# A graph attention layer with an expert layer: first norm folded into the projection, second norm on ScalarE, choices by eight-largest and index search

## The chip, the cores and the metric

One NeuronCore of one Trainium2 chip runs the whole program. The metric is the device time of one execution in microseconds (us), the median of three runs. The engines are TensorE (PE; its weight loads PEld), VectorE (DVE), ScalarE (ACT), GpSimd (POOL) and SyncE (SP), which here only issues DMAs.

## The reference

```python
x = x + gnn(layernorm(x), adj, W, a)         # x: 32 graphs x 256 nodes x 128
x = x + ffn(layernorm(x), Wg, bg, W1, b1, W2, b2)

def gnn(x, adj, W, a):
    h = einsum('bnd,od->bno', x, W)
    e = (h @ a_left)[:, :, None] + (h @ a_right)[:, None, :]
    e = where(e > 0, e, 0.2 * e);  e = where(adj == 0, -1e9, e)
    return einsum('bij,bjd->bid', softmax(e), h)

def ffn(x, ...):                             # 8192 tokens, 8 experts, hidden 512
    top_w, top_i = top_k(x @ Wg + bg, 2);  top_w = softmax(top_w)
    return sum over the two chosen experts e of  top_w * (gelu(x @ W1[e] + b1[e]) @ W2[e] + b2[e])
```

`layernorm` subtracts the mean of the 128 features and divides by sqrt(variance + 1e-5), with no learned scale.

## The kernel before

The 8192 tokens are 64 tiles of 128. The program has three stages: attention and routing in 8 batches (four graphs g, each of two tiles t, so BT = 8 tiles), then 71 expert tiles of 256 gathered rows, then a final pass that adds the weighted expert rows to X. Each engine has its own program in one block; all order between engines comes from semaphores, and within an engine the order is the one written in its `batch` function.

A batch goes through three phases, and each engine's `batch(i, j, l)` works on three batches at once: i in scores, j = i - 1 in the attention product and the second norm, l = i - 2 in routing. For batch i:

- DVE computes bn_stats and, in `factors`, bn_aggr and a chain of small operations on 8 or 16 numbers per partition (rstd by Newton steps, then shift = -mean * rstd). Two sets are held, 0 for the first norm and 1 for the second.
- ACT's `normalise` writes xn = X * rstd + shift (8 tiles); PE's `turn_first` transposes it, ACT copies it to xnT; PE's `project` makes h and its product with a_left (129 columns of wT) and, from the replicated wr_rep, the right scores broadcast over all partitions (line 609). ACT's `copy_h` brings h into SBUF.
- DVE's `mask` turns adj into 0 or -1e30 in S, `right_scores` adds the broadcast scores and takes the row maximum, `row_maxima` gives negm. ACT's `add_left` (line 433), DVE's `leaky` (line 848) and ACT's `probs` (line 440) finish the probabilities; PE transposes them, ACT copies them (`turned_probs`), PE multiplies with h (`attend`), DVE adds to X (`residual`).
- The second norm xn2 is written half by DVE (tiles 0 to 3, line 861) and half by ACT (tiles 4 to 7, line 454); in the last batches by DVE alone. PE transposes it (`turn_second`), ACT copies it (`turned_second`), PE makes the router's logits (`route`, line 643).
- Routing: DVE's `first_choice` and `second_choice` each run `choose`: maximum, comparison, product with a ramp, maximum, comparison, five chained operations on 64 numbers, with bn_stats of batch i + 2 set between them. PE's `rank` counts rows in front, `destinations` makes the target rows, `rows` the packed row as two f16 halves.
- POOL's `scatter` writes each token's row to its expert's region in HBM, one indirect DMA (line 368) per tile and choice, sixteen per batch. Between the first eight and the second eight it runs `low_weights` for one expert (line 377, two subtractions on 128 x 512); the first expert's comes ahead of all scatters.

ACT splits each expert's weights into f16 halves: `high_weights` (line 475) and `scaled_weights` (line 483), one expert per batch from batch 1 on. Their scales need the maxima of |W1| and |W2| (DVE, line 923) and an all-reduce on POOL.

The expert stage starts when all scatters have landed (`sp.wait_ge(s_scat[parity], ...)`). These few lines set what the prediction speaks of, PE's order at the start of a batch:

```python
project(i, 0, j is None); project(i, 1, j is None)
turn_second(l, 1, True)
for g in range(G): route(l, g)
for g in range(2, G): attend(j, g, ...)
turn_first(i + 1, 0); project(i, 2, ...); rank(l); project(i, 3, ...); turn_first(i + 1, 1)
```

Of the kernel before, what the change touches and what calls it, by code (L numbers as in the profile page):

```python
# [26 lines left out]
P = 128  # L27
# [8 lines left out]
def graph_moe(nc, x, adj, W, a, Wg, bg, W1, b1, W2, b2, out):  # L36
# [34 lines left out]
    with ExitStack() as ctx:  # L71
# [15 lines left out]
        ramp = sb("ramp", [P, BT, E])  # L87
# [6 lines left out]
        wT = sb("wT", [P, D + 1])  # L94
        wr = sb("wr", [P, 1])
        wr_rep = sb("wr_rep", [P, P])
# [20 lines left out]
        xn = sb("xn", [P, BT, D])  # L117
# [5 lines left out]
        shift = sb("shift", [P, 2, BT])  # L123
        xnT = sb("xnT", [P, G, N])
        xn2T = sb("xn2T", [P, G, N])
        h_sb = sb("h_sb", [P, G, GT, D + 1])
# [10 lines left out]
        tmp = sb("tmp", [P, BT, E])  # L137
        oh1 = sb("oh1", [P, BT, E])
        oh2 = sb("oh2", [P, BT, E])
        picks = sb("picks", [P, BT, E], BF16)  # L140
        picks_before = sb("picks_before", [P, E])
        picks_sum = sb("picks_sum", [P, E])
        picks_before16 = sb("picks_before16", [P, E], BF16)
        m1 = sb("m1", [P, BT])
        m2 = sb("m2", [P, BT])
        f1 = sb("f1", [P, BT])
        f2 = sb("f2", [P, BT])
# [33 lines left out]
        s_x = sem("s_x")  # L181
# [10 lines left out]
        s_xn = sem("s_xn")  # L192
        s_t1 = sem("s_t1")
        s_ts1 = sem("s_ts1")
        s_hr = sem("s_hr")
# [58 lines left out]
        COUNT = MISC[:, 192:192 + E]  # L254

# [12 lines left out]
        def _(sp):  # L268

            def load_x(b):  # L270
                sp.dma_start(X[:, bass.ds(b * BT, BT), :], x_v[:, bass.ds(b * BT, BT), :]).then_inc(s_x, 16)
# [3 lines left out]

            load_x(0)
            for dst, src in ((w_in[:, :], W), (wg[:, :], Wg),
                             (b1_in[0:E * C, :], b1.rearrange("e (c p) -> (e c) p", p=P))):
                sp.dma_start(dst, src).then_inc(s_wl, 16)
            load_adj(0)  # L280
            sp.wait_ge(s_x, 16)
            load_x(1)
            sp.dma_start(w1f[:, :].rearrange("p (e h) -> p e h", e=E), W1.rearrange("e d h -> d e h")
                         ).then_inc(s_w1, 16)
            sp.dma_start(w2f[:, :].rearrange("p (k d) -> p k d", d=D), W2.rearrange("e (c p) d -> p (e c) d", p=P)
                         ).then_inc(s_w2, 16)

            sp.wait_ge(s_const, 2)
            sp.dma_start(rows_d[E * RS:E * RS + SPARE * T, :].rearrange("(h p) r -> p h r", p=P),
                         filler[:, :, :]).then_inc(s_filled, 16)  # L290
            for b in range(1, NB - 1):
                sp.wait_ge(s_x, b * 16 + 16)
                load_x(b + 1)
                sp.wait_ge(s_mask, b * G)
                load_adj(b)
            sp.wait_ge(s_mask, (NB - 1) * G)
            load_adj(NB - 1)
# [43 lines left out]
        def _(pool):  # L341
# [3 lines left out]
            pool.memset(picks_before[:, :], 0.0)  # L345
# [8 lines left out]
            pool.iota(ramp[:, :, :], pattern=[[0, BT], [-1, E]], base=E, channel_multiplier=0,  # L354
# [46 lines left out]
        def _(act):  # L401
# [4 lines left out]
            def normalise(b, q):  # L406

                act.wait_ge(s_rstd, b + 1)
                act.sem_inc(s_aturn, 1)
                for t in range(q * 2 * GT, (q + 1) * 2 * GT):  # L410
                    last = act.activation(xn[:, t, :], X[:, bass.ds(b * BT + t, 1), :], ACT.Identity,
                                          bias=shift[:, 0, t:t + 1], scale=rstd[:, 0, t:t + 1])
                last.then_inc(s_xn, 1)

            def turned_first(i, q):
                act.wait_ge(s_t1, i * Q + (q + 1))
                act.activation(xnT[:, 2 * q:2 * q + 2, :], T_BANK[:, :].rearrange("p (g n) -> p g n", g=2), ACT.Copy
                               ).then_inc(s_ts1, 1)
# [5 lines left out]
            def copy_h(i, g):  # L424
                act.wait_ge(s_hr, i * G + (g + 1))
                act.activation(h_sb[:, g, :, :], HB[g % 2][:, 0:GT * (D + 1)].rearrange("p (t d) -> p t d", t=GT),
                               ACT.Copy).then_inc(s_h, 1)

            def add_left(i):
                act.wait_ge(s_negm, i + 1)  # L430
                for g in range(G):
                    for t in range(g * GT, (g + 1) * GT):
                        last = act.activation(S[:, t, :], S[:, t, :], ACT.Identity,  # L433
                                              bias=h_sb[:, g, t % GT, D:])
# [14 lines left out]
            def second_norm(j):  # L449

                act.wait_ge(s_rstd2, j + 1)
                act.sem_inc(s_aturn, 1)
                for t in range(2 * GT, BT):
                    last = act.activation(xn2[:, t, :], X[:, bass.ds(j * BT + t, 1), :], ACT.Identity,
                                          bias=shift[:, 1, t:t + 1], scale=rstd[:, 1, t:t + 1])
                last.then_inc(s_xn2[1], 1)
# [30 lines left out]
            def batch(i, j, l, more):  # L487


# [10 lines left out]
                if more:  # L500
                    turned_first(i + 1, 0)
# [6 lines left out]
                if more:  # L508
                    turned_first(i + 1, 1)
                if j is not None:  # L510
                    scaled_weights(j)
                if i is not None:
                    add_left(i)
                    if l is not None:
                        second_pack(l)
# [5 lines left out]
                if l is not None and i is None:  # L521
                    second_pack(l)
                if j is not None:
                    if more:
# [622 lines left out]
```

## Time and profile before

| | |
|---|---|
| median of 3 runs | 558.66 us (550.76 to 566.13) |
| profiled execution | 559.08 us, span 557.3 us |
| busy over the span | PE 339.5, PEld 304.7, DVE 427.5, ACT 312.4, POOL 337.5 us |
| 76.20 to 101.90 us (one batch of scatters) | PE 16.52, DVE 23.03, ACT 21.43, POOL 20.00 us busy of 25.70 |
| 127.70 to 153.50 us | PE 16.23, DVE 23.40, ACT 21.64, POOL 19.92 us busy of 25.80 |
| 228.20 to 250.80 us | PE 6.09, DVE 16.31, ACT 4.83, POOL 17.81 us busy of 22.60 |
| 272.40 to 557.30 us (experts and final pass) | PE 201.99, DVE 208.81, ACT 137.40, POOL 178.09 us busy of 284.90 |

The span is one execution as the profiler recorded it. Busy time of an engine excludes waits, branches and the issue of DMAs, so an engine that waits 0.3 us between two short instructions is not busy in between. The stretches end where a batch's first scatter starts. An answer of the timeline gives, for merged neighbours, the start, the time from first start to last end, and how many there are; in square brackets stands idle time before it and what ended that.

### The profile page before, as it was taken

The page shows a single profiled execution, that of the slowest core. Times are in us where ns is not written, and L with a number is a line of the kernel's source. Part 1 is how long each engine was busy: PE and PEld are TensorE (multiplying, and loading weights), DVE is VectorE, ACT ScalarE, POOL GpSimd, SP SyncE. Part 2 cuts the span into 40 slices and gives each one's busy share as a digit, 9 for nine tenths or more (in the row PEclk, how much of TensorE's full clock was granted, in tenths as well). Part 3 has the DMA queues.
Part 4 walks back from the last instruction along what each step waited for, and adds up shares of the span by engine and source line. Part 5 has one row for each costly group of instructions (what it writes and reads, how often), then busy time and mean ns, then how long its engine had stood idle before and what let it go on. Part 6 is the DMA issues. An engine that isn't in the chain of part 4 may idle for free.

```text
span 557.3 us, 12318 instructions
## 1 busy us (share of the span) xinstructions
PE 339.5 (61%) x3465; PEld 304.7 (55%) x3465; DVE 427.5 (77%) x1304; ACT 312.4 (56%) x713; POOL 337.5 (61%) x302
## 2 busy tenths in 40 slices
PE   1644848485664936300099999999789988850000
PEld 1543737475563826300089999887678878750000
DVE  5988998999999897681069999767676877660897
ACT  3479887978898765210077777655566656520000
POOL 2000148787787888776417777888888888875000
PEclk9778979786978778555589999999999999995555
DMA  8953224251313111114145464553333443111996
GB/s 282 292 139 115 64 65 133 68 156 40 123 40 118 40 43 44 52 43 123 43 69 114 94 112 103 88 88 79 82 65 83 89 88 60 44 37 46 323 345 202
DMA packets 115313, 58.98 MB, mean 106 GB/s; under 512 B 63995, under 2 KB 108960, under 8 KB 115252
## 3 DMA queue, kind: packets, MB, share of 16 engines
q1 hardware_dynamic: 97872, 36.63, 27.4%
q0 software_dynamic: 8640, 16.87, 10.4%
q10 hardware_dynamic: 8740, 4.72, 2.8%
q8 instruction: 32, 0.52, 0.4%
q14 instruction: 29, 0.24, 0.2%
HBM read 25.85 MB, written 23.94 MB: 89 GB/s over the span
## 4 chain that ended last, share of the span: by engine, by line
POOL 47%; issue 30%; DVE 6%; DMA 5%; PE 5%; DVEq 1%; ACT 1%; POOLq 1%; SPq 0%
POOL expert_rows L368 24%; POOL expert_out L391 20%; DVE X L1116 4%; DMA expert_out<-y_sb,tag 3%; POOL w1l L377 2%; POOL w2l L377 2%; DVEq L1116 1%; PE bank L627 1%; PE bank L609 1%; DVE y_sb L1096 1%; ACT S L433 1%; POOLq L391 1%; DMA wf<-expert_out 1%; PE bank L618 1%; PE bank L720 1%
## 5 line engine op out<-in xcount | busy, mean ns | idle before, releaser
L391 POOL DMA_INDIRECT expert_out<-y_sb,tag x142 | 178.1, 1254 | 61.0 <-issue 40.5
L561 ACT ACTIVATE S<-bank,b1T,inv 128x256 f32<-128x256 f32 x284 | 137.4, 564 | 106.5 <-PE bank L722 67.6
L736 PE MATMUL bank<-w2h,adj_sb 128*128 x568 | 103.9, 218 | 18.1 <-DVE hl L1086 17.5
L738 PE MATMUL bank<-w2h,hl 128*128 x568 | 102.7, 219 | 0.0
L737 PE MATMUL bank<-w2l,adj_sb 128*128 x568 | 102.6, 218 | 0.0
L720 PE MATMUL bank<-xT,w1h 128*128 128x256 f16 x284 | 78.7, 277 | 31.9 <-DMA xT<-expert_rows 31.9
L1086 DVE SCALAR_TENSOR_TENSOR hl<-S,scale,adj_sb 128x1024 f16<-128x1024 f32 x71 | 91.2, 1284 | 2.5
L368 POOL DMA_INDIRECT expert_rows<-pack_even,target_even x64 | 68.9, 1077 | 36.3 <-issue 18.3
L368 POOL DMA_INDIRECT expert_rows<-pack_odd,target_odd x64 | 68.2, 1066 | 23.0 <-issue 20.1
L1084 DVE TENSOR_SCALAR adj_sb<-S,scale 128x1024 f16<-128x1024 f32 x71 | 55.3, 779 | 31.1 <-ACT S L561 30.3
L721 PE MATMUL bank<-xT,w1h 128*128 128x256 f16 x284 | 78.7, 277 | 0.0
L722 PE MATMUL bank<-xT,w1l 128*128 128x256 f16 x284 | 78.6, 277 | 0.0
L736 PEld LDWEIGHTS bank<-w2h,adj_sb 128*128 128x128 f16 x568 | 55.3, 97 | 24.9 <-issue 23.6
L1096 DVE SCALAR_TENSOR_TENSOR y_sb<-bank,inv,b_rep 128x256 f32<-128x256 f32 x71 | 34.1, 481 | 42.4 <-DMA expert_out<-y_sb,tag 32.8
L618 PE MATMUL bank<-ident,S 128*128 128x128 f32 x128 | 28.6, 375 | 57.6 <-ACT S L440 57.6
L737 PEld LDWEIGHTS bank<-w2l,adj_sb 128*128 128x128 f16 x568 | 55.3, 97 | 2.9 <-issue 0.2
L738 PEld LDWEIGHTS bank<-w2h,hl 128*128 128x128 f16 x568 | 55.3, 97 | 0.0
L618 PEld LDWEIGHTS bank<-ident,S 128*128 128x128 f32 x128 | 21.1, 194 | 61.9 <-ACT S L440 61.9
L1116 DVE SCALAR_TENSOR_TENSOR X<-wf,wts,X 128x128 f32 x128 | 35.3, 347 | 16.0 <-DMA wf<-expert_out 13.6
L720 PEld LDWEIGHTS bank<-xT,w1h 128*128 x284 | 28.2, 99 | 34.9 <-issue 32.0
L627 PE MATMUL bank<-h_sb,pT 128*128 128x128 f32 x256 | 43.3, 331 | 1.0 <-DVE rmax L832 1.0
L627 PEld LDWEIGHTS bank<-h_sb,pT 128*128 128x128 f32 x256 | 40.2, 243 | 2.3 <-issue 1.4
(147 smaller groups left out, 674.2 us busy)
## 6 DMA issues: line engine op xcount, KB each, us to landing
adj_sb<-in_adj_dram SPq DMA_DIRECT2D x8, 1024.0 KB
wf<-expert_out SPq DMA_DIRECT2D x32, 256.0 KB, 5.9
X<-in_x_dram SPq DMA_DIRECT2D x8, 512.0 KB, 7.7
out_dram<-X ACTq DMA_DIRECT2D x16, 256.0 KB, 5.5
expert_out<-y_sb,tag POOLq DMA_INDIRECT x142
wf<-in_L_ffn_W_dram SPq DMA_DIRECT2D x1, 2048.0 KB, 11.8
xT<-expert_rows SPq DMA_TRANSPOSE x71, 3.0
tag<-expert_rows SPq DMA_DIRECT2D x71, 1.0 KB
```

What stands on the lines that cost most here:

```text
L368: pool.indirect_dma_start(rows_d[:, :], bass.IndirectOffsetOnAxis(ap=targets[b % 2][:, c, t:t + 1], axis=0), packs[b % 2][:, c, t, :], Non ...
L391: pool.indirect_dma_start(y_d[:, :], bass.IndirectOffsetOnAxis(ap=tag[:, s % TS, half, :].bitcast(U32), axis=0), y_sb[:, s % 4, half * P:( ...
L561: ins = act.activation(hid[:, k, c * T:(c + 1) * T], Z[k][c // 2][:, (c % 2) * T:(c % 2 + 1) * T], ACT.Gelu, bias=b1T[:, bass.ds(e * C + c ...
L627: last = pe.matmul(AR[g % 2][:, t * P:(t + 1) * P], pT[:, g, n * N + t * P:n * N + (t + 1) * P], h_sb[:, g, n, 0:D], start=(n == 0), stop= ...
L720: pe.matmul(z, hi, xT[:, s % XS, 0:T], start=True, stop=False)
L721: pe.matmul(z, hi, xT[:, s % XS, T:2 * T], start=False, stop=False)
L722: last = pe.matmul(z, lo, xT[:, s % XS, 0:T], start=False, stop=True)
L736: pe.matmul(y, hh[:, u % 4, at], hi, start=(c == 0), stop=False)
L737: pe.matmul(y, hh[:, u % 4, at], lo, start=False, stop=False)
L738: last = pe.matmul(y, hl[:, u % 4, at], hi, start=False, stop=(c == C - 1))
L1086: dve.scalar_tensor_tensor(hl[:, k, :], hid[:, s % 2, :], scale[:, 2:3], hh[:, k, :], ALU.mult, ALU.subtract).then_inc(s_split, 1)
L1116: last = dve.scalar_tensor_tensor(xt, yf[:, k, c, t, :], wts[:, c, bass.ds(q * FT + t, 1)], xt, ALU.mult, ALU.add)
```

## The change

- The first norm is no longer applied to x. W's rows lose their mean over the input features on DVE (`w_mean`), which makes the mean of x drop out of the product; PE transposes and projects raw X; the factor rstd is applied by ACT in `copy_h`, now eight instructions per batch of 130 columns. `normalise` and xn go, and statistics of set 0 are made for i + 1 in place of i + 2.
- wT has a 130th column with W's product with a_right. The broadcast of the right scores is made from the copied h by a new PE function `right`: two products with the identity per graph, with the column as a broadcast stationary operand. `right(i, 0)` and `right(i, 1)` stand behind `route(l, ...)`.
- The second norm of batches 0 to 6 is on ACT alone; that of batch 7 is shared.
- `choose` goes: `choices` runs `max` (eight largest, sorted) and `max_index` on each tile's eight logits, and compares both found positions at once.
- The maximum of W1 comes behind row_maxima of batch 0, that of W2 behind row_maxima of batch 1, the scales behind leaky of batch 1. Weights are split from batch 2 on; POOL's `low_weights(b)` stands between the halves of scatter b for every b.
- SP loads w_in first, wg behind adj(0), w2f behind x(2), and writes the filler in batch 2. X's loads have a semaphore each.

```diff
 # POOL
-            low_weights(0)
             for b in range(NB):
                 scatter(b, 0, s_pack)
-                if b + 1 < NB:
-                    low_weights(b + 1)
+                low_weights(b)
                 scatter(b, 1, s_pack2)
 # ACT
             def copy_h(i, g):
-                act.wait_ge(s_hr, i * G + (g + 1))
-                act.activation(h_sb[:, g, :, :], HB[g % 2][:, 0:GT * (D + 1)].rearrange("p (t d) -> p t d", t=GT),
-                               ACT.Copy).then_inc(s_h, 1)
+                act.wait_ge(s_hm, i * G + (g + 1))
+                act.wait_ge(s_rstd, i + 1)
+                for t in range(GT):
+                    n = g * GT + t
+                    last = act.activation(h_sb[:, g, t, :], HB[g % 2][:, t * (D + 2):(t + 1) * (D + 2)], ACT.Copy,
+                                          scale=rstd[:, 0, n:n + 1])
+                last.then_inc(s_h, 1)
-            def second_norm(j):
+            def second_norm(j, shared):
                 act.wait_ge(s_rstd2, j + 1)
-                for t in range(2 * GT, BT):
+                for t in range(2 * GT if shared else 0, BT):
...
                 if l is not None:
                     turned_second(l, 1)
-                if more:
-                    normalise(i + 1, 0)
-                    normalise(i + 1, 1)
-                if j is not None:
-                    high_weights(j)
+                if e is not None:
+                    high_weights(e)
 # PE
-            def project(i, g, first):
+            def project(i, g):
...
+            def right(i, g):
+                pe.wait_ge(s_h, i * G + (g + 1))
+                if i:
+                    pe.wait_ge(s_x1, (i - 1) * G + (g + 1))
+                elif g >= 2:
+                    pe.wait_ge(s_s, g - 1)
+                for t in range(GT):
+                    last = pe.matmul(AR[g % 2][:, N + t * P:N + (t + 1) * P],
+                                     h_sb[:, g, t, D + 1:D + 2].broadcast_to([P, P]), ident[:, :],
+                                     start=True, stop=True)
+                last.then_inc(s_hr, 1)
...
                     for g in range(G):
                         route(l, g)
+                if i is not None:
+                    right(i, 0)
+                    right(i, 1)
                 if j is not None:
                     for g in range(2, G):
...
                 if i is not None:
+                    right(i, 2)
+                    right(i, 3)
                     turn_probs(i, 0)
+            pe.wait_ge(s_centred, 1)
+            pe.transpose(PREP[:, 0:D], w_in[:, :], ident[:, :])
+            pe.wait_ge(s_wl, 16 * 5)
+            pe.transpose(PREP[:, 256:256 + E * C + 2], b1_in[:, :], ident[0:E * C + 2, 0:E * C + 2]
+                         ).then_inc(s_prep_ps, 1)
             turn_first(0, 0)
 # DVE
+            def choices(l, b):
...
+                for t in range(BT):
+                    last = dve.max(top[:, t, :], lg[:, t, :])
+                rout.beside(last, b, (2, 3))
+                for t in range(BT):
+                    last = dve.max_index(top_at[:, t, :], top[:, t, :], lg[:, t, :])
+                rout.beside(last, b, (4, 5))
+                rout.beside(dve.tensor_tensor(
+                    oh[:, :, :, :],
+                    ramp[:, :].rearrange("p (c t e) -> p c t e", c=1, t=1).broadcast_to([P, 2, BT, E]),
+                    top_at[:, :, 0:2].rearrange("p t (c o) -> p c t o", o=1).broadcast_to([P, 2, BT, E]),
+                    ALU.is_equal), b, (6, 7))
...
                 if i is not None:
                     row_maxima(i)
+                if i == 0:
+                    maximum(0, w1f, s_w1)
...
+                if i == 1:
+                    maximum(1, w2f, s_w2).then_inc(s_amax, 1)
...
-                if j is not None:
-                    second_norm(j, shared)
+                if i is None:
+                    second_norm(j)
```

## Rows read from the trace of the kernel before

**Rows 1.** The page: GB/s moved in 40 equal slices; chain of waits by engine.

```profile
GB/s 282 292 139 115 64 65 133 68 156 40 123 40 118 40 43 44 52 43 123 43 69 114 94 112 103 88 88 79 82 65 83 89 88 60 44 37 46 323 345 202
...
POOL 47%; issue 30%; DVE 6%; DMA 5%; PE 5%; DVEq 1%; ACT 1%; POOLq 1%; SPq 0%
```

**Rows 2.** Timeline of POOL, attention stage: start us, us, instruction, idle before and releaser.

```profile
76.22 1.31 POOL L368 DMA_INDIRECT expert_rows<-pack_even,target_even  x1 [16.49 <-DVE target_even L919]
...
127.98 0.96 POOL L368 DMA_INDIRECT expert_rows<-pack_even,target_even  x1 [1.47 <-DVE target_even L919]
...
129.25 3.24 POOL L368 DMA_INDIRECT expert_rows<-pack_even,target_even  x1 [0.30 <-issue]
...
140.09 1.17 POOL L377 TENSOR_TENSOR w1l<-wf,w1h 128x512 f16<-128x512 f32 x1
...
204.28 0.96 POOL L368 DMA_INDIRECT expert_rows<-pack_odd,target_odd  x1 [0.30 <-issue]
...
271.39 0.96 POOL L368 DMA_INDIRECT expert_rows<-pack_odd,target_odd  x1 [0.31 <-issue]
```

**Rows 3.** Timeline of DVE over one steady batch, 120 to 160 us.

```profile
127.54 0.17 DVE L919 CAST target_even<-target_f 128x16 uint32<-128x16 f32 x1
...
129.17 2.48 DVE L848 SCALAR_TENSOR_TENSOR S<-S 128x512 f32<-128x512 f32 x4
...
135.77 1.12 DVE L861 TENSOR_SCALAR xn<-X,mv,rstd 128x128 f32<-128x128 f32 x4 [0.25 <-DVE shift L813]
...
139.60 0.42 DVE L832 CUSTOM_DVE_ANT_0 S<-S,bank 128x256 f32<-128x256 f32 x1 [0.58 <-PE bank L609]
...
141.16 1.83 DVE L824 TENSOR_SCALAR S<-adj_sb 128x512 f32<-128x512 int32 x2
...
142.91 0.86 DVE L882 BATCH_NORM_STATS2 stats<-X 128x6 f32<-128x128 f32 x4
...
147.25 1.12 DVE L854 SCALAR_TENSOR_TENSOR X<-bank,rsum,X 128x128 f32<-128x128 f32 x4
...
152.10 0.17 DVE L842 SCALAR_TENSOR_TENSOR negm<-nsum 128x8 f32<-128x8 f32 x1
```

**Rows 4.** Timeline of ACT: the batch before and the steady one.

```profile
60.66 1.64 ACT L454 ACTIVATE xn<-X,shift,rstd 128x128 f32<-128x128 f32 x4
...
126.45 3.30 ACT L433 ACTIVATE S<-S,h_sb 128x256 f32<-128x256 f32 x8 [0.20 <-DVE negm L842]
...
138.63 1.64 ACT L454 ACTIVATE xn<-X,shift,rstd 128x128 f32<-128x128 f32 x4
...
140.65 0.64 ACT L426 ACTIVATE h_sb<-bank 128x258 f32<-128x258 f32 x2
```

**Rows 5.** Timeline of PE: its first matmul, and the start of the steady batch.

```profile
7.61 0.45 PE L582 MATMUL bank<-ident,w_in 128*128 128x128 f32 x1 [7.61 <-DMA b_in<-in_L_ffn_b_dram]
...
138.82 0.60 PE L609 MATMUL bank<-xnT,wr_rep 128*128 128x256 f32 x2
...
140.81 2.08 PE L643 MATMUL bank<-wg,xn2T 128*128 128x8 f32 x16
```

**Rows 6.** Timeline of DVE: two kinds of small operation.

```profile
131.57 1.16 DVE L799 BATCH_NORM_AGGREGATE mv<-stats 128x2 f32<-128x6 f32 x16
...
146.00 0.22 DVE L872 TENSOR_TENSOR tmp<-lg,m 128x64 f32<-128x64 f32 x1
```

**Rows 7.** Timeline of DVE over the first three batches.

```profile
24.33 4.42 DVE L923 TENSOR_REDUCE wmax<-wf 128x1 f32<-128x4096 f32 x1
...
32.76 2.48 DVE L848 SCALAR_TENSOR_TENSOR S<-S 128x512 f32<-128x512 f32 x4
...
51.89 2.48 DVE L848 SCALAR_TENSOR_TENSOR S<-S 128x512 f32<-128x512 f32 x4
...
63.20 0.41 DVE L832 CUSTOM_DVE_ANT_0 S<-S,bank 128x256 f32<-128x256 f32 x1
...
74.44 0.17 DVE L842 SCALAR_TENSOR_TENSOR negm<-nsum 128x8 f32<-128x8 f32 x1
```

More of the change, by code:

```diff
@@ L180, in graph_moe @@
         s_filled = sem("s_filled")
-        s_x = sem("s_x")
+        s_x = [sem(f"s_xin{i}") for i in range(NB)]
+        s_win = sem("s_win")
+        s_centred = sem("s_centred")
         s_adj = sem("s_adj")
@@ L405, in _ @@
                           ).then_inc(s_wl, 16)
[L406 to L413, printed above, removed]
             def turned_first(i, q):
                 act.wait_ge(s_t1, i * Q + (q + 1))
-                act.activation(xnT[:, 2 * q:2 * q + 2, :], T_BANK[:, :].rearrange("p (g n) -> p g n", g=2), ACT.Copy
+                act.activation(xT_g[:, 2 * q:2 * q + 2, :], T_BANK[:, :].rearrange("p (g n) -> p g n", g=2), ACT.Copy
                                ).then_inc(s_ts1, 1)
@@ L520, in batch @@
                     turned_probs(i, 3)
-                if l is not None and i is None:
-                    second_pack(l)
                 if j is not None:
-                    if more:
-                        second_norm(j)
+                    second_norm(j, shared=i is None)
                     turned_second(j, 0)
@@ L673, in batch @@
                         attend(j, g, (j + 1) * G + ((g - 1) if i is not None else 0))
-                if more:
+                if i is not None and i + 1 < NB:
                     turn_first(i + 1, 0)
                 if i is not None:
-                    project(i, 2, j is None)
+                    project(i, 2)
                 if l is not None:
@@ L680, in batch @@
                 if i is not None:
-                    project(i, 3, j is None)
-                if more:
+                    project(i, 3)
+                if i is not None and i + 1 < NB:
                     turn_first(i + 1, 1)
                 if i is not None:
+                    right(i, 2)
+                    right(i, 3)
                     turn_probs(i, 0)
@@ L940, in scales, with batch @@
                 dve.tensor_scalar(inv[:, 0:1], inv[:, 0:1], 1.0 / X_SCALE, None, ALU.mult).then_inc(s_scale, 1)
-            def batch(i, j, l, more, weights=False, shared=True):
-                if l is not None:
-                    rout.begin(l * ROUT)
+            def batch(i, j, l):
+                ahead = i + 1 if i is not None and i + 1 < NB else None
                 if j is not None:
@@ L969, in batch @@
                         mask(i, j, 3)
-                    if weights:
-                        maximum(1, w2f, s_w2).then_inc(s_amax, 1)
                 if l is not None:
-                    first_choice(l, i + 2 if more else None)
-                    second_choice(l)
+                    choices(l, ahead)
                 if j is not None:
```

296 lines of the change are left out of this document (121 added, 175 removed).

## The prediction

> **What bounds the kernel now.** I read the chain of waits first: GpSimd (POOL) holds 47% of it and "issue", the gaps between its instructions, 30% [rows 1]. POOL's timeline shows why. Its 128 row scatters of the attention stage run from 76.22 to 272.35 us with hardly a pause; the expert stage begins only behind the last [rows 2]. One scatter costs 1.27 us (127.98 to 129.25); a batch has sixteen of them (20.2) and the two low-weight subtractions (2.4), 22.6 us. The second scatter of a batch takes 3.24 in place of 0.96 while VectorE (DVE) runs the four leaky operations from 129.17 on [rows 2, 3]: 24.9 us. Yet batches come 25.85 us apart (negm at 126.45 for ACT, at 152.10 + 0.2 for the next [rows 3, 4]), each behind a short wait for DVE's targets, 1.47 at 127.98 [rows 2]. So two cycles of almost one length run side by side: POOL's, and that of the batches, which delivers targets.
>
> The second is read on DVE, ScalarE (ACT) and TensorE (PE) together, from one negm to the next. ACT gets negm at 126.45, adds the left scores, packs, exponentiates and copies transposes, and is through at 138.63, 12.2 us later [rows 4]. DVE meanwhile does pack, statistics, leaky, factors and its four second-norm tiles, then residuals and two masks, and starts right_scores(i, 0) at 139.60, 0.58 behind PE's broadcast product of 138.82 [rows 3, 5]. From there to its negm at 152.10 + 0.2 are 12.7 us [rows 3]. 13.15 + 12.7 = 25.85. The reader should see that ACT's end (138.63) and DVE's start (139.60) lie 1 us apart: what is put behind ACT's end and ahead of right_scores is paid in full.
>
> **The steady batches.** After the change right_scores(i, 0) waits for right(i, 0), which stands on PE behind project, turn_second(l, 1) and all of route, and needs copy_h(i, 0). From ACT's end on, per batch:
> - ACT does all eight second-norm tiles, where four took 138.63 to 140.17, 1.54 [rows 4] (the group's 1.64 counts its last write): 3.1. Four are new here; what they replace on DVE (1.12 [rows 3]) lay under ACT's 12.2.
> - turned_second(j, 0): 140.65 - 140.17 = 0.5.
> - copy_h(i, 0) and copy_h(i, 1): now four instructions with a pointer scale instead of two of 0.27. Bounds per instruction: 0.27 (two in 0.53) and 0.41 (eight left-score additions, 256 wide with one pointer, in 3.30) [rows 4]. I take 0.33, between them, as the tile is half as wide as either: 1.3.
> - turned_second(l, 1): 0.5, then half of route, 2.08/2 = 1.0, which waits for it [rows 5]; the first half fits before.
> - right(i, 0): two f32 matmuls, taken as one group of the old broadcast product, 0.6, and a handover of 0.1 [rows 5].
>
> Sum 7.1: right_scores starts 12.2 + 7.1 = 19.3 after negm, not 13.15. By then DVE has long done its masks and idles some 6 us.
>
> From right_scores to negm the work gets less. In the batch that met no POOL work this stretch is 63.20 to 74.44 + 0.1, 11.3 us [rows 7]; in the loop 12.7, because masks 2 and 3 take 1.83 beside POOL's subtractions of 140.09 [rows 2, 3]. Those stay 12.6 us behind the targets and so fall into DVE's new idle time: I start from 11.3. choices: before 142.91 to 147.25, 4.34 [rows 3]. After: eight statistics 1.6 (four in 0.8 [rows 3]), sixteen max and max_index calls, one wide comparison, bias, picks and gap 0.5. The calls are shown nowhere: bounds 0.07 each (bn_aggr, sixteen in 1.16) and 0.26 (146.00 to the next chained small operation) [rows 6]. They are independent of each other, so I take 0.12, 1.9 in all: 4.0, a gain of 0.3. The fused products and sums of destinations gain 0.2; picks_total's second operation goes, but its time was PE's wait as well: nothing. 10.8.
>
> The Trainium skill (Vector Engine (DVE) Microarchitecture Reference, The match/index hardware) makes an index search two instructions, a load of eight values and the search; VectorE: DVE Perf Modes, errata table, gives 58 cycles plus elements at 0.96 GHz. An estimate from both is 0.07 per max and 0.14 per search, 1.7 for the sixteen and 0.2 less per batch than mine; no row here shows either. The skill's ScalarE: Activation LUTs (What ACT_TABLE_LOAD costs) adds 93 ns for each pointer operand, the direction in which the plain copy (0.27) and the addition with a pointer (0.41) differ [rows 4]; it speaks against the new copy_h.
>
> New cycle: 19.3 + 10.8 = 30.1 us against 25.85, +4.25. POOL's 24.9 no longer decides in the loop. Five such cycles lie between the first and the sixth targets: **+21.3**. ACT's removed normalise gains nothing: it stood behind copy_h(i, 0) and (i, 1), off this chain. Its other copies of h (2 and 3) fit where ACT waits for PE. high_weights and scaled_weights only move by a batch on ACT.
>
> **Start.** Gone ahead of the first leaky: factors of batch 1 (some fifteen small chained operations of up to 0.26 [rows 6], 3.5) and the W2 maximum, 4.42 [rows 7]. So DVE alone could begin 7.9 earlier, at 24.8 in place of 32.76. But PE's first act waited until 7.61 for a load [rows 5] and now waits for wg, queued behind 1 MB of adj: by the 282 GB/s of the first slice [rows 1], 3.7 later. Behind that stand turn, copy, project, scaled copy and right in single file, and the W1 maximum (4.4) now stands between negm and leaky. Bounds 24.8 and 33; I take 30: -2.7. In batch 1 the W2 maximum comes ahead of leaky (51.89 [rows 7]), +4.4, and 0.6 of the lead is lost to the longer way over copy_h and right: leaky at 54.2, +2.3; the scales behind it stay under ACT. ACT's end moves with it, 60.66 to 63.0 [rows 4], and the 7.1 brings right_scores(2, 0) to 70.1 against 63.20; with 10.8 more, negm is at 80.9 against 74.54: **+6.3**. SP's queue loses the filler ahead of x(2) and adj(1); both are early in either case.
>
> **End.** The sixth batch's scatters began at 204.28, in step with their targets, and the last three batches of scatters took from there to 272.35, 68.1 us, POOL then behind DVE [rows 2]. It will be so again: the targets of the last two come quicker than 22.6 apart, the second norm being shared there. But low_weights(7), 2.4, now stands between the last halves; as low_weights(0) it had run in POOL's idle time. 204.28 + 6.3 + 21.3 + 68.1 + 2.4 = 302.4 against 272.35: **+30**. The expert stage and the final pass are unchanged and start at the end of the scatters.
>
> The profiled execution took 559.08 us (span 557.3), 0.4 above the median 558.66: 559 + 30 = **589 us**.
>
> **Rivals.**
> - *POOL still sets the pace* (0.18). If ACT's part shrinks so that right_scores comes within 14.5 of negm, the cycle stays under POOL's 24.9. Then: first scatter +2 (start only), three waits of 1.2 gone, low_weights(7) +2.4: 560. For: DVE loses work, and POOL's margin is only 1 us now. Against: program order on PE and ACT, above.
> - *Faster: scatters earlier and unblocked* (0.10). DVE is the lighter by the tiles (1.12) and the start by 2.7; if in addition the 2.3 of the second scatter went, since it is DVE's leaky that costs it [rows 2, 3], POOL would run 8 x 22.6 = 181 from 73 on, to 254: 541. It decides if the batch cycle falls below 22.6. Against: targets are still followed by statistics and leaky. The Trainium skill (SBUF — State Buffer, Who interferes with whom) has an exclusive lock on the ports that VectorE and GpSimd share, held for a whole instruction by whoever came first; the 3.24 us scatter and the 1.83 us mask pair agree with it [rows 2, 3], and by it the stall comes back wherever leaky and a scatter meet.
> - *Half of it* (0.09): PE and ACT hide some 2 to 3 us of the 7.1: cycle 27.5, 573.
> - *Small calls dear* (0.05): at 0.26 each the sixteen cost 4.2, +2.3 per cycle: 604, and over that with dearer searches.
> - As forecast: 0.58. Its own range is 577 to 600: calls at 0.07, copies at 0.27 and leaky at 24.8 take off 4.8, 1.4 and 5.2 (the first two over six batches); copies at 0.41, calls at 0.2 put on 2 and 8.
>
> **The numbers.** 560 to 608 leaves out the faster rival, the lower half of the second, and a little above. A change under 2% (548 to 570), about what a measurement can tell, is not told from none. Slower 0.72 (forecast, half, dear calls), same 0.18, faster 0.10.
>
> **What would show it.** In the changed trace: batches of scatters 30 us apart with POOL waiting 4 to 5 us for targets each time; right_scores of t = 0 released by PE's right some 19 after negm, DVE idle about 6 ahead of it; ACT's eight tiles in 3.1 straight after its last probability copy; masks 2 and 3 at 0.75. First scatter at about 82.5, last near 302. Wrong if POOL runs without a wait, or if right_scores starts within 15 of negm.

## The result, and the profile after

The changed kernel took 591.73 us (median of 4, 591.53 to 594.36) against 558.57 for the kernel before: ratio 1.065, 95% interval 1.054 to 1.077. The forecast was 589, slower with 0.72. Medians here and below are of all runs of a kernel; the ratios leave out its slow ones (585.69 us of `f1_filler`, whose median without it is 574.22, and 559.85 us of `c1_best`, among others).

The page of the changed kernel, busy time and the chain of waits by engine:

```profile
PE 362.8 (61%) x3529; PEld 332.3 (56%) x3529; DVE 401.6 (68%) x1339; ACT 310.5 (53%) x719; POOL 334.9 (57%) x301
...
POOL 43%; issue 34%; DVE 9%; DMA 7%; PE 3%; DVEq 1%; ACT 1%; POOLq 1%; SPq 1%; ACTq 0%
```

VectorE's busy time fell by 26 us and the kernel became slower by 33: the work that left was not the work that ended last. GpSimd still leads the chain, but it now waits in every steady batch. Its timeline (start, duration, instruction, idle before it and what ended that), which answers to [rows 2]:

```profile
79.39 1.31 POOL L363 DMA_INDIRECT expert_rows<-pack_even,target_even  x1 [29.49 <-DVE target_even L889]
...
98.61 1.15 POOL L372 TENSOR_TENSOR w1l<-wf,w1h 128x512 f16<-128x512 f32 x1 [7.19 <-issue]
...
143.85 0.96 POOL L363 DMA_INDIRECT expert_rows<-pack_even,target_even  x1 [6.54 <-DVE target_even L889]
145.11 3.23 POOL L363 DMA_INDIRECT expert_rows<-pack_even,target_even  x1 [0.30 <-issue]
...
174.75 0.96 POOL L363 DMA_INDIRECT expert_rows<-pack_odd,target_odd  x1 [6.54 <-DVE target_odd L889]
...
307.11 0.96 POOL L363 DMA_INDIRECT expert_rows<-pack_odd,target_odd  x1 [0.30 <-issue]
```

From the third batch on GpSimd waits 5.7 to 6.5 us for VectorE's targets, where 1.47 stood; the two batches shown start 30.9 us apart, where 25.85 stood. The steady batch on ScalarE and VectorE, answering to [rows 3, 4]:

```profile
142.31 3.30 ACT L421 ACTIVATE S<-S,h_sb 128x256 f32<-128x256 f32 x8 [1.57 <-DVE negm L823]
...
154.53 3.17 ACT L441 ACTIVATE xn<-X,shift,rstd 128x128 f32<-128x128 f32 x8
157.60 0.58 ACT L434 ACTIVATE xn2T<-bank 128x512 f32<-128x512 f32 x1
158.16 0.63 ACT L413 ACTIVATE h_sb<-bank,rstd 128x130 f32<-128x130 f32 x2
```
```profile
162.33 0.42 DVE L813 CUSTOM_DVE_ANT_0 S<-S,bank 128x256 f32<-128x256 f32 x1 [7.44 <-PE bank L586]
...
163.70 0.95 DVE L805 TENSOR_SCALAR S<-adj_sb 128x512 f32<-128x512 int32 x2
164.57 0.20 DVE L850 TENSOR_TENSOR lg<-bank,bg_rep 128x64 f32<-128x64 f32 x1
...
165.09 0.62 DVE L854 MAX8 top<-lg 128x8 f32<-128x8 f32 x8
...
168.28 1.11 DVE L835 SCALAR_TENSOR_TENSOR X<-bank,rsum,X 128x128 f32<-128x128 f32 x4
...
173.01 0.17 DVE L823 SCALAR_TENSOR_TENSOR negm<-nsum 128x8 f32<-128x8 f32 x1
```

From negm to the end of ScalarE's last probability copy it is 12.2 us, as before, and the eight tiles take 3.1. VectorE sits idle for 7.44 ahead of 162.33, where `right` releases it, 7.8 after 154.53. TensorE in that stretch of the steady batch:

```profile
156.21 1.05 PE L615 MATMUL bank<-ident,xn 128*128 128x128 f32 x4 [2.22 <-ACT xn L441]
157.05 1.94 PE L575 MATMUL bank<-wT,xT_g 128*128 128x130 f32 x8
158.79 1.06 PE L615 MATMUL bank<-ident,xn 128*128 128x128 f32 x4
159.64 1.95 PE L622 MATMUL bank<-wg,xn2T 128*128 128x8 f32 x16
161.45 1.14 PE L586 MATMUL bank<-ident,h_sb 128*128 128x128 f32 x8
```

and the engines by stretch of 2 us (busy time of PE, PEld, DVE, ACT and POOL, granted clock of TensorE as a share of 2.4 GHz, DMA share, GB/s):

```profile
154.00:156.00 2.00, 0.00 (x0) 0.00 (x0) 0.88 (x3) 1.97 (x5) 1.68 (x3) 1.00 0.16 52
156.00:158.00 2.00, 1.79 (x9) 1.79 (x10) 0.00 (x0) 2.00 (x6) 2.00 (x2) 0.58 0.10 33
158.00:160.00 2.00, 2.00 (x13) 2.00 (x12) 0.00 (x0) 1.54 (x6) 1.53 (x3) 0.56 0.05 17
```

TensorE sat idle for 2.2 us with 1.00 granted, and then worked at the lower of its two levels, 1.2 GHz: four turned tiles take 1.05 and 1.06, where four of `turn_first` take 0.60 at 2.4 GHz later in the batch (at 169.11). These are steps of the very path that the change lengthened. The pause alone does not bring the clock down: behind the same 2.22 us the four turned tiles took 0.66 at 61.80, in batch 2, with 1.00 granted.

**Where the 33 us are**, by the starts of the scatters. First one +3.2 (79.39 for 76.22); from the first to the sixth batch 156.1 in place of 128.1, +28.0; the last three batches 72.6 in place of 68.1, +4.5; together the last scatter ends 35.7 later (308.07 for 272.35). Experts and final pass took 282.0 in place of 284.95, -2.9. The spans differ by 32.8.

### The profile page after: what moved, and what is told of

It is laid out like the page before. It is cut to its first block, busy times and chain, and to the rows that moved or that the text cites. A ratio compares the mean times of both kernels' runs of the same rounds, so it can differ in the third digit from the quotient of the medians.

```text
span 590.1 us, 12533 instructions
## 1 busy us (share of the span) xinstructions
PE 362.8 (61%) x3529; PEld 332.3 (56%) x3529; DVE 401.6 (68%) x1339; ACT 310.5 (53%) x719; POOL 334.9 (57%) x301
## 3 DMA queue, kind: packets, MB, share of 16 engines
HBM read 25.85 MB, written 23.94 MB: 84 GB/s over the span
## 4 chain that ended last, share of the span: by engine, by line
POOL 43%; issue 34%; DVE 9%; DMA 7%; PE 3%; DVEq 1%; ACT 1%; POOLq 1%; SPq 1%; ACTq 0%
POOL expert_rows L363 23%; POOL expert_out L384 17%; DMA expert_out<-y_sb,tag 5%; DVE X L1059 4%; POOL w1l L372 2%; POOL w2l L372 2%; DVE wmax L893 1%; DMA wg<-in_L_ffn_Wg_dram 1%; DVE y_sb L1039 1%; DVEq L1059 1%; DVE hl L1029 1%; PE bank L606 1%; DMA wf<-expert_out 1%; DVE S L813 1%; PE bank L567 1%
## 5 line engine op out<-in xcount | busy, mean ns | idle before, releaser
L384 POOL DMA_INDIRECT expert_out<-y_sb,tag x142 | 174.6, 1230 | 60.8 <-issue 40.2
L724 PE MATMUL bank<-w2h,adj_sb 128*128 x568 | 105.0, 220 | 12.9 <-DVE hl L1029 12.4
L726 PE MATMUL bank<-w2h,hl 128*128 x568 | 104.1, 220 | 0.0
L725 PE MATMUL bank<-w2l,adj_sb 128*128 x568 | 103.9, 220 | 0.1
L1027 DVE TENSOR_SCALAR adj_sb<-S,scale 128x1024 f16<-128x1024 f32 x71 | 56.6, 797 | 34.4 <-ACT S L543 33.7
L813 DVE CUSTOM_DVE_ANT_0 S<-S,bank 128x256 f32<-128x256 f32 x64 | 23.3, 418 | 56.1 <-PE bank L586 47.9
L606 PE MATMUL bank<-h_sb,pT 128*128 128x128 f32 x256 | 53.4, 386 | 4.5 <-DVE rmax L813 4.5
L606 PEld LDWEIGHTS bank<-h_sb,pT 128*128 128x128 f32 x256 | 50.5, 298 | 6.5 <-issue 5.7
L708 PEld LDWEIGHTS bank<-xT,w1h 128*128 x284 | 28.4, 100 | 38.3 <-issue 35.3
```

The lines of the kernel that those rows point to most:

```text
L384: pool.indirect_dma_start(y_d[:, :], bass.IndirectOffsetOnAxis(ap=tag[:, s % TS, half, :].bitcast(U32), axis=0), y_sb[:, s % 4, half * P:( ...
L606: last = pe.matmul(AR[g % 2][:, t * P:(t + 1) * P], pT[:, g, n * N + t * P:n * N + (t + 1) * P], h_sb[:, g, n, 0:D], start=(n == 0), stop= ...
L708: pe.matmul(z, hi, xT[:, s % XS, 0:T], start=True, stop=False)
L724: pe.matmul(y, hh[:, u % 4, at], hi, start=(c == 0), stop=False)
L725: pe.matmul(y, hh[:, u % 4, at], lo, start=False, stop=False)
L726: last = pe.matmul(y, hl[:, u % 4, at], hi, start=False, stop=(c == C - 1))
```

## The experiments

Theory A is the forecast's: what stands on ScalarE and TensorE between the last probability copy and the right scores is paid in full, beyond the little that GpSimd's pace still hides. Theory P: GpSimd's own stream sets the pace. Theory D: VectorE's amount of work does. C came later: TensorE's lower clock stretches the path. The kernel before took 559.60, 558.21 and 559.72 us beside the three sets of runs (`e1` to `e4`; `a1` to `b2`; the rest).

### Undoing parts of the change

`e1_right_ahead` puts the two right-score products ahead of the router:

```diff
-                    turn_second(l, 1, True); for g in range(G): route(l, g)
                 right(i, 0); right(i, 1)
+                    turn_second(l, 1, True); for g in range(G): route(l, g)
```

> The changed kernel with right(i, 0) and right(i, 1) on PE ahead of turn_second(l, 1) and route, in place of behind them. Theory A (the row of waits from ACT's last probability copy to right_scores sets the batch): right_scores(i, 0) comes 5.1 us after ACT's end in place of 7.8, but the logits then come at 8.2 and DVE waits 0.9 for them: 1.8 less per batch, six batches, about 581 us against 592. Theory P (POOL's own stream, with the low weights between the scatters, sets it): no change, 592. Theory D (DVE's work, the small max and max_index calls among it, sets it): no change, 592.

`e2_norm_shared` gives four of the eight second-norm tiles back to VectorE:

```diff
-                    second_norm(j, shared=i is None)
+                    second_norm(j, shared=True)
```

> The changed kernel with the second norm shared in every batch, as before the change: tiles 0 to 3 on DVE at the end of its batch, 4 to 7 on ACT. Theory A: ACT's part of the chain is 1.54 shorter and PE idles less ahead of it, 2.2 less per batch, about 579 us. Theory P: no change, 592. Theory D: DVE gets 1.1 us more per batch, so 597 to 598.

`e3_both` has the two edits together.

> Both edits: right ahead of route, and the second norm shared. Theory A: right_scores 3.4 us after ACT's end, logits at 6.6, so 3.4 to 3.6 less per batch, a cycle of 27.8 us, about 571 us. Theory P: 592. Theory D: 597.

Measured: 576.13 (ratio to before 1.029, 1.022 to 1.035), 579.17 (1.033, 1.026 to 1.041), 572.94 (1.023, 1.017 to 1.028); the scatters ended at 291.4, 296.3 and 289.6 in place of 308.1. GpSimd's stream was the same in all of them, and in the second VectorE had more to do. So P and D are refuted, each by a run that should not have become faster. The gains, 15.6 and 12.6, do not add: both together gave 18.8. The order of TensorE brought 5 us more than theory A gave it. The right scores came 5.1 us behind ScalarE's end, as A had it, but two things came with the new order. Over the 5 us from 1.5 behind ScalarE's end TensorE's granted clock was 1.00 in all batches but one, where the changed kernel had 0.66 in all but the first, and this behind the same 2.22 us of idling (at 149.30, four turned tiles in 0.66). And from negm to ScalarE's end it took 11.1 to 11.3 us in four of the five steady batches, not 12.2. Why the order of TensorE moves its clock stays open. In the third kernel that second stretch was 12.3 to 12.4 us again in three batches, which may be part of why the gains do not add. VectorE in the third kernel:

```profile
178.78 0.42 DVE L813 CUSTOM_DVE_ANT_0 S<-S,bank 128x256 f32<-128x256 f32 x1 [3.07 <-PE bank L586]
```

with ScalarE's last copy at 174.71: right scores 3.6 after its end, not 7.8. The cycle is 27.2.

### A further step, which failed

`e4_copies_ahead` makes `project`, `copy_h` and `right` of the next batch's graphs 0 and 1 ahead of the second norm, on TensorE and ScalarE; the norm stays on ScalarE.

```diff
+                    project(i + 1, 0); project(i + 1, 1); right(i + 1, 0); right(i + 1, 1)
                 if j is not None: turn_second(j, 0, i is not None)      # TensorE
+                    copy_h(i + 1, 0); copy_h(i + 1, 1)
                 if j is not None: second_norm(j, shared=i is None)      # ScalarE
```

> The changed kernel, second norm all on ACT, but project, copy_h and right of graphs 0 and 1 of the next batch stand ahead of the second norm, at the end of the batch before. Theory A: right_scores 1.3 to 1.5 us after ACT's end; the second norm now delays the logits, which come 6.3 after ACT's end, so 4 less per batch: a cycle of 27.1, about 567 us. Theory P and theory D: 592.

Measured 586.8 (581.48 to 588.84; 1.044, 1.034 to 1.054). VectorE shows that the step itself worked and what took its place:

```profile
155.88 0.42 DVE L820 CUSTOM_DVE_ANT_0 S<-S,bank 128x256 f32<-128x256 f32 x1 [1.23 <-PE bank L589]
...
161.79 0.23 DVE L857 TENSOR_TENSOR lg<-bank,bg_rep 128x64 f32<-128x64 f32 x1 [3.38 <-PE bank L625]
...
168.97 0.42 DVE L820 CUSTOM_DVE_ANT_0 S<-S,bank 128x256 f32<-128x256 f32 x1 [2.16 <-PE bank L589]
```

The right scores start 2 us after ScalarE's last copy, 6 earlier than in the changed kernel, but the logits, a product of the eight tiles, now end a wait of 3.38, and the second pair of right scores another of 2.16: the norm's 3.1 us are on the path either way. The cycles then shorten in the course of the run (stretches of 30 us, columns as above):

```profile
150.00:180.00 30.00, 19.93 (x120) 18.44 (x120) 20.52 (x114) 20.70 (x54) 19.61 (x19) 0.73 0.28 87
180.00:210.00 30.00, 19.92 (x145) 18.47 (x144) 24.41 (x126) 23.25 (x62) 22.08 (x21) 0.82 0.24 76
```

Up to 172 us the cycles from negm to negm were 30.2 to 30.5, at a mean granted clock of 0.73 in the first stretch; then 27.4 at 0.82, with the same program, and 26.6 into the last batch, which has no next one to prepare. That made the clock a suspect.

### GpSimd's part

`a1_no_subtractions` leaves out GpSimd's subtractions: the low halves of the expert weights are zeros set at the start, so it computes with the high halves alone. `a2_subtract_early` adds one subtraction of 128x4 elements behind the all-reduce.

```diff
-                    last = pool.tensor_tensor(lo[:, at], full[:, at], hi[:, at], ALU.subtract)     # a1
+            pool.memset(w1l[:, :], 0.0); pool.memset(w2l[:, :], 0.0)                               # a1
+            pool.tensor_tensor(early[:, :], ident[:, 0:4], ident[:, 4:8], ALU.subtract)            # a2
```

> The changed kernel without POOL's subtractions: low_weights only counts its semaphore, and the low halves of the weights are zeros set once at the start, so the low part of every weight is left out of the result. Theory A (the row PE-ACT-PE-ACT-PE-DVE sets the batch, POOL waits for it): nothing in the steady cycles; the stall of the masks in the first cycle goes (1.5), and the last three batches of scatters, where POOL is behind, get 2.4 shorter each: about 583 us against 592. Theory P (POOL's stream sets the pace): eight times 2.4 and the 7.2 us in front of the first subtraction go, about 566.

> The changed kernel with one tiny subtraction (128 x 4) on POOL right behind its all-reduce. POOL sat 7.2 us ahead of its first real subtraction, in the middle of the first batch's scatters; in the kernel before it sat as long in POOL's idle time. If that is a one-time cost of the first such instruction behind the all-reduce, the gap moves to the idle time. Theory A: POOL has that slack in the first batch, so only the collision of masks and subtractions goes: 1.5 to 3 us, about 589. Theory P: 7.2, about 585. If the gap is no one-time cost it stays, and so does the time.

`a1` took 596.55 (1.069, 1.058 to 1.080), where neither theory had it. Its timeline of GpSimd says why:

```profile
4.53 3.59 POOL L342 MEMSET w2l<- 128x4096 f16 x1
8.06 1.59 POOL L343 MEMSET filler<- 128x1792 f32 x1
19.53 0.18 POOL L344 IOTA filler<- 128x14 uint32 x1 [9.88 <-issue]
```

The two fills I had put in and an idle time behind them (0.30 us in the changed kernel) made the constants ready 16.5 us later and the first scatter 12.7 us later. From there to the end of the scatters it took 221.1 in place of 228.7: 7.6 less, near theory A's 8.7, and its batches came 30.7 apart, as in the changed kernel, though GpSimd had 2.3 less to do in each. That again speaks against P; as a total the run decides nothing. It also shows what the subtractions cost VectorE: without them its pairs of masks took 0.75 or 0.76 us in every batch. `a2` took 590.35 (1.059, 1.052 to 1.065), as A had it, though the difference of 1.4 us from the changed kernel is small against the noise. Its trace is plainer: the gap of 7.19 us moved ahead of the scatters, where GpSimd is idle anyway (58.68 us, idle 7.65), and the first cycle of scatters went from 33.4 to 30.9.

### Parts of the change in the kernel before

`b1_norm_on_act` puts the second norm of batches 0 to 5 on ScalarE alone; `b2_choices` takes only the choices by eight-largest and index search, with the fused destinations.

```diff
-                for t in range(2 * GT, BT):     # ScalarE, second_norm
+                for t in range(BT):
-                if j is not None: second_norm(j, shared)                    # VectorE
+                if j is not None and not shared: second_norm(j, shared)
```

> The kernel before with one part of the change: ACT does all eight tiles of the second norm of batches 0 to 5, DVE none of them. Theory A: right_scores now waits for ACT's fourth tile, the transposes, project and the broadcast product, 3.0 us after ACT's end in place of 1.0, and the logits come later too: 2 per batch, about 571 us against 559.6. Theory D (DVE's work sets the batch, which the change meant to relieve): 1.1 us less on DVE per batch, 553 to 556.

> The kernel before with one part of the change: choices by max and max_index, the fused comparison, and the fused products and sums of destinations. In the changed trace choices takes 3.7 us (164.57 to 168.28) where the old one took 4.34, and destinations 0.2 less. Theory A: in the kernel before DVE is on the chain, so the batch gets 0.8 shorter, until POOL's 24.9 per batch sets it: 3 to 4 us, about 556 us against 559.6. Theory D (the small calls are a loss): no change or slower, 560 to 563.

`b1` took 570.75 (1.020, 1.010 to 1.030). Nothing else had changed, and VectorE did less; its right scores waited for TensorE:

```profile
148.49 0.42 DVE L833 CUSTOM_DVE_ANT_0 S<-S,bank 128x256 f32<-128x256 f32 x1 [3.06 <-PE bank L610]
```

Its cycles from negm to negm were 26.4 to 26.6 in three batches, with TensorE's granted clock at 1.00 behind ScalarE's end, and 28.4 and 28.5 in two, with 0.66 there (5 us from 118.7 and from 200.3). The lower level is thus part of this price too. So moving four tiles costs 12.5 us, more than a third of the whole loss. `b2` took 557.06 against 558.21 (0.997, 0.993 to 1.000): no difference that counts. In its profile the five cycles of the loop took 124.8 us for 128.1, a gain of 3.3 as A had it. The first scatter came as much later (79.52 for 76.22): VectorE waited 1.32 us for the load of W2 at 26.22 and 2.20 for one of X at 34.61, where the kernel before waited 0 and 0.69. The edit does not touch those loads.

### TensorE's clock

`f1_filler` is the changed kernel with needless transposes of the identity on TensorE, eight while ScalarE works up to the first probabilities, twelve ahead of `turn_second(j, 0)`:

```diff
+                    pe.wait_ge(s_sum, i * G + G); filler_work(8)
                     turn_probs(i, 0)
...
+                    filler_work(12)
                     turn_second(j, 0, i is not None)
```

> The changed kernel, with needless identity transposes on TensorE (they write a bank that nobody reads then): eight after the last left-score addition, ahead of the first turned probabilities, twelve ahead of turn_second(j, 0). Question: of the 7.8 us from ScalarE's last probability copy to the right scores in the steady batches, 7.1 were predicted and 7.0 measured in batch 2, where the granted clock was full; from batch 3 on TensorE runs turn_second, project and route at the lower level. Theory C (the lower clock stretches the chain): with the filler the granted clock of that stretch is 1.00, the 7.8 go back to 7.0 and the attention products behind masks 2 and 3 to half their length; cycles 31.0 fall by 0.8 to 1.5, five of them by 4 to 8: 585 us, range 582 to 588. Rival N (the clock costs nothing there, ScalarE and VectorE set the length): the clock rises, the cycles stay: 591, or up to 4 more for the filler itself.

Measured 575.95 (573.95 to 585.69; 1.029, 1.023 to 1.036): 15.8 us below the changed kernel, by adding work. TensorE:

```profile
147.35 1.47 PE L593 MATMUL bank<-ident 128*128 128x128 f32 x12
149.73 0.66 PE L619 MATMUL bank<-ident,xn 128*128 128x128 f32 x4 [0.91 <-ACT xn L441]
150.22 1.06 PE L575 MATMUL bank<-wT,xT_g 128*128 128x130 f32 x8
```

VectorE and ScalarE in the same batch:

```profile
148.04 3.17 ACT L441 ACTIVATE xn<-X,shift,rstd 128x128 f32<-128x128 f32 x8
155.05 0.42 DVE L820 CUSTOM_DVE_ANT_0 S<-S,bank 128x256 f32<-128x256 f32 x1 [6.07 <-PE bank L586]
```

and the batch before that one, whose second filler starts at 118.87, by stretches of 2 us:

```profile
118.00:120.00 2.00, 2.00 (x21) 2.00 (x20) 1.70 (x6) 1.27 (x4) 1.43 (x2) 1.00 0.20 66
120.00:122.00 2.00, 1.09 (x11) 0.85 (x9) 0.00 (x0) 2.00 (x7) 1.70 (x2) 1.00 0.10 33
122.00:124.00 2.00, 2.00 (x19) 1.75 (x17) 0.00 (x0) 2.00 (x7) 1.39 (x3) 1.00 0.19 64
```

At 2.4 GHz `turn_second` takes 0.66 for 1.05 and `project` 1.06 for 1.94; ScalarE's end to right scores is 7.0 us in all six steady batches, not 7.8, which is what theory C gave. The stretch from negm to ScalarE's end, which the prediction took over from before, is 10.7 (137.32 to 148.04) and 11.5 to 11.6 in turn, not 12.2: the clock rises earlier while the probabilities are turned (7.2 us behind negm in this batch, 10.6 in the changed kernel's), and they hold ScalarE up less. The filler ahead of the probabilities itself runs at the lower level (1.97 at 140.68). The last four cycles, from negm to negm, fell from 30.7 to 28.6 on average. The gain was twice what C gave: I had counted the clock only behind ScalarE's end. By the ends of the scatters (296.2 for 308.1) 11.9 us lie where the filler stands; the rest of the profiled difference, 6 us, lies in the expert stage, which I return to below.

`e5_copies_shared` joins `e4`, the shared norm and `a2`'s early subtraction; `e6_copies_filler` adds the filler (eight and six) to that.

> The changed kernel with three edits at once: projection, copies of h and right scores of the next batch's first two graphs ahead of the second norm; the second norm shared with VectorE in every batch; a tiny subtraction on GpSimd straight behind the all-reduce. The first edit alone gave cycles of 30.4 us while TensorE's granted clock was 0.73 and of 27.4 when it was 0.82, with a new wait for the logits. Theory A (what lies between ScalarE's last copy and the logits is paid, wherever it is put): the shared norm takes 1.5 to 2 us off that wait, the early subtraction 2 off the first batch: cycles 28.5 then 26, in all 573 us, range 567 to 580. Rival (the lower clock decides): cycles stay above 29: 583.

> The same three edits with the filler transposes as well (eight ahead of the turned probabilities, six ahead of turn_second(j, 0)). Theory C: at full clock the cycle comes to 25.5 to 26 in all batches, near GpSimd's 24.9: 564 us, range 560 to 570. Rival N (the clock costs nothing): as without the filler, 573, or 2 more.

Measured 568.73 (1.016, 1.010 to 1.021) and 562.05 (1.004, 1.001 to 1.007), the scatters' end at 284.5 and 279.3. So the filler alone is worth 6.7 us here, its second trial. With everything undone or hidden the folded kernel is level with the one before within half a per cent, not under it: `e6`'s cycles are 25.3 to 25.9, GpSimd waits 0.93 and 1.47, and an old cost is back on VectorE:

```profile
143.14 2.68 DVE L821 TENSOR_SCALAR S<-adj_sb 128x512 f32<-128x512 int32 x2
```

Masks 2 and 3 are back beside GpSimd's subtractions, 2.68 where they take 0.76 alone. In the kernel before they took 1.64 to 2.68 in the steady batches (1.83 in [rows 3]); here five batches of six take 2.6 to 2.7.

### A further version of the kernel before

`c1_best` is the kernel before with `b2`'s choices and two moves:

```diff
                     right_scores(i, 0); right_scores(i, 1)
+                    if weights: maximum(0, w1f, s_w1)          # was ahead of right_scores(0, 0)
...
+                    maximum(1, w2f, s_w2)                      # behind leaky of batch 0
...
-                if b + 1 < NB: low_weights(b + 1)              # GpSimd
+                if b + 1 < NB - 2: low_weights(b + 1)
+            for e in (E - 2, E - 1): ... dve.tensor_tensor(lo, full, hi, ALU.subtract)   # behind the tables
```

> The kernel before, not the changed one, with the choices by eight-largest and index search and two moves that the traces suggest. First, the maximum of W1 stands behind the first two right scores and that of W2 behind leaky of batch 0, where VectorE waits for ScalarE; the scales behind residual(0, 3) and ScalarE's first weight split behind its last copy of xT. Second, the subtractions of the last two experts go from GpSimd, which sets the pace of the last three batches, to VectorE, idle from 253 to 282 us. Expected: first scatter 2 to 3 us earlier (77 for 79.5), the last three batches of scatters 4 to 5 shorter (64 for 68.5); in all 6 to 7 below the version with the choices alone, 551 us, range 548 to 555. If VectorE's targets of the last batches are late instead, the second part gives only 2: 554.

Measured 551.18 (544.65 to 559.85, 6 runs; ratio 0.984, 0.980 to 0.988), as expected, and the only version below both kernels. Its profile, of the fastest run, has the first scatter at 77.02. That is earlier than the 79.52 of `b2`, which waited for loads, but not earlier than the 76.22 of the kernel before, so the first move is not shown to gain anything. Against the kernel before, the five cycles took 124.8 us for 128.1 and the last three batches 64.8 for 68.1. GpSimd's last three batches follow without a wait for targets and without a subtraction:

```profile
201.83 0.96 POOL L363 DMA_INDIRECT expert_rows<-pack_odd,target_odd  x1 [0.30 <-issue]
...
224.34 0.96 POOL L363 DMA_INDIRECT expert_rows<-pack_even,target_even  x1 [0.30 <-issue]
...
244.62 0.96 POOL L363 DMA_INDIRECT expert_rows<-pack_odd,target_odd  x1 [0.30 <-issue]
```

## Why the prediction came out, and which of its steps missed

- **The mechanism held.** ScalarE's eight tiles straight behind its last copy in 3.1; right scores released by TensorE; GpSimd waiting 5.7 to 6.5 (4 to 5 forecast) for targets from the third batch on; both halves of the cause were found again one by one (`e1`, `e2`, `b1`).
- **ScalarE's end to right scores**, forecast 7.1: 7.0 in batch 2 (60.11 to 67.11), 7.8 from batch 3 on. The term missed that TensorE would work at its lower level there (with the clock at 1.00 in `f1` it is 7.0); the copies of h were cheaper than taken (four in 1.12 at 63.67, not 1.3), the eight tiles right.
- **Right scores to negm**, forecast 10.8: 10.9. Inside it the choices took 3.7, not 4.0: eight `max` some 0.07 each (0.62 the group), load and search together 0.135 per tile, 1.6 in all, where I took 0.12 for every call, 1.9; masks 2 and 3 took 0.76 to 0.98, not always 0.75. By the Trainium skill (VectorE: DVE Perf Modes, the table of The TRN2 errata, with the two instructions of Vector Engine (DVE) Microarchitecture Reference, The match/index hardware) the sixteen calls were estimated at 1.7; the trace agrees with that better than with my guess.
- **The cycle**, forecast 30.1: 31.0, 30.9, 30.6, 30.1, and a first one of 33.4. The first has a cause that the forecast did not contain: GpSimd's idle 7.19 ahead of its first subtraction fell, in the kernel before, into idle time (subtraction at 57.46, first scatter at 76.22); with `low_weights(0)` moved between the halves of the first scatter it is paid, and pushes the subtractions onto VectorE's masks (2.35 there). `a2` removed it (30.9). Loop +28.0 against +21.3: 3.3 of the 6.7 missed are this first cycle, 2.2 the other four, and 1.2 an error of my sum, which took 25.85 for each of the five old cycles, though the starts of the scatters in [rows 2] are only 128.1 apart, 25.6 a cycle.
- **Start**, forecast +6.3: +3.2. leaky(0) came at 28.32, not 30, and leaky of batch 1 at 52.39, not 54.2: the single file of load, turn, copy, project was shorter than the middle I took between 24.8 and 33. ScalarE was through 7.7 us behind that second leaky, at 60.11, not 8.8. The wait for wg was as forecast (TensorE at 11.39).
- **End**, forecast +2.4: +4.5; the subtractions of the last expert 2.3; 1.19 of waiting for the seventh targets, for the 0.30 between two scatters, which I had put at nothing; and two longer scatters beside VectorE's work (3.24 at 236.74, where 2.54 stood, and 1.95 at 277.14, where 0.96 is usual).
- **Expert stage**, forecast unchanged: -2.9. Between the profiles of this study, none of which touches it but for its start, the time behind the last scatter went from 275.9 to 287.1 us. What decides that stayed open; it is an uncertainty of some 5 us in every comparison of two single profiles, and the medians carry the verdicts.

So 589 against 591.7 is closer than the steps deserve: the scatters' end was forecast 5.7 too early, with the start 3.1 too late inside it, and the experts gave 2.9 back. That these cancel to 2.7 us is luck; the sign and the place of the cost are not. Of the rivals, "GpSimd still sets the pace" needed right scores within 14.5 us of negm; they came at 20.0.

## What to carry to other kernels

Where two cycles of nearly one length run side by side, the work to take off is in a stretch that somebody waits for, and the total of an engine does not show which that is; here VectorE's 26 us less went into its idle time, and four tiles moved onto ScalarE cost 12.5 us by themselves. Read what stands between one engine's last act and the next engine's first in a batch, and price every step put there at both clock levels of TensorE: in the changed kernel this path ran at 1.2 GHz, and with two products in another order, behind the same pause, at 2.4. Only the trace of the new order shows which. A first use or a one-off cost that sits in idle time becomes visible as soon as it is moved into the loop.

## What the runs showed of the hardware

- Needless matmuls made the kernel 2.7% faster, 11.9 us of it in the stages where they stand. TensorE, idle 7.8 us ahead of each steady batch's probabilities, fell to 1.2 GHz in that time, rose, and ran at 1.2 GHz again on the path; with the filler the path ran at 2.4. A pause of 2.22 us was followed by 1.2 GHz in most batches of the changed kernel and by 2.4 in most of `e1`, so what decides is not shown here. The kernel before has 7.3 us of idle time and 0.50 granted ahead of its turned probabilities too, and a filler alone was not tried in it.
- GpSimd's first elementwise subtraction behind the all-reduce had 7.2 to 7.7 us of idle time ahead of it, and its first iota behind three long fills 9.9 in place of 0.3. In all these cases the trace has a pair of short MODIFY_POOL_CONFIG records of GpSimd's queue right ahead of the idle time (91.5 in the changed kernel, 51.0 in `a2`, 50.3 in the kernel before, 9.7 in `a1`). Such a pair also stands at 2.9 in the changed kernel, ahead of only 0.3, so by themselves they do not set the cost.
- Two masks of VectorE took 0.76 us alone and up to 2.69 beside GpSimd's subtractions, and a scatter 3.23 in place of 0.96 beside VectorE's leaky. The Trainium skill (SBUF — State Buffer, Who interferes with whom) has whichever of the two engines comes first hold their shared ports for a whole instruction. Both directions are seen here, but the scatter that started at 129.25 ended at 132.49, behind all four leaky operations (129.17 to 131.65) and not behind one.
